# Attention with a stage bias: the first batch from contiguous copies, the later biases from a repeated embedding

## The chip, the cores and the metric

The kernel runs on one core of a Trainium2 chip. The metric is the device time of one execution in microseconds. Three executions of the kernel before took 720.55, 720.83 and 721.34 us, so the median is 720.83 us.

## The reference

For each of 32 batches, x is a 512x512 matrix of fp32 and f another one, which serves as key and as value. A stage number, from 0 to 5, picks one row of a 6x512 table (the embedding) for each batch. What is computed is

```
bias = embed[stage[b]][:, None]            # one number per query row s
q    = x[b] + bias                         # 512 x 512
a    = softmax(q @ f[b].T, axis=-1)        # 512 x 512
out[b] = x[b] + a @ f[b]
```

All of it is in fp32, and the outputs are fp32.

## The kernel before

The work is cut into 128 tiles of 128 query rows, four tiles to a batch. Each fp32 operand of a product is split into a high part, rounded to a shorter format, and a low part, which is the rest. A product is then three groups of four matmuls of 128x128 by 128x512: high with high, low with high, high with low. So each tile c has 12 matmuls of scores (`scores(c)`, into `ps_s`) and 12 of values (`values(c)`, into `ps_o`), all issued from line 575.

The host stores x and f twice, once as they are (`x_p`, `f_p`) and once transposed (`x_t`, `f_t`), so that each load of a batch is one DMA of 1 MB with 8 KB for each partition. The buffers of q, k, v and x hold two batches each, and the load for batch b+2 is issued when the last reader of batch b is through.

For each tile the engines do this. GpSimd (POOL) adds the bias to q (`add_bias`, line 291) and makes the low part of v. ScalarE (ACT) makes the high parts, the exponentials with their row sums (`exponentials`, line 369) and the high part of the transposed probabilities. VectorE (DVE) makes the low parts, the row maxima (`maximum`, line 462), the transposition of the probabilities in 32x32 blocks (`transpose_probabilities`, line 478) and the result (line 490). Between exponential and transposition the probabilities are moved between partitions by four DMAs of 64 KB from one part of SBUF to another (`move_probabilities`, line 184, below "the move of tile c"). All DMAs are issued by SyncE (SP), in the order written in the program, and share one queue.

The order of each engine's work is written by hand. After an opening with its own order come steps, one for each tile: TensorE (PE) does scores(c) and then values(c-3). In the opening PE does scores(0) to scores(3), values(0), values(1), scores(4), and only then the steps. SP's step c moves the probabilities of tile c, issues a load (k of batch b+2 in phase 0, x of batch b and the bias of batch b+2 in phase 1, q in phase 2, v in phase 3) and stores the result of tile c-4.

The bias is made from the stage numbers. Six small DVE instructions (lines 505 to 517) turn them into a one-hot matrix of 6x32. Two matmuls with column 0 of it (lines 644 and 645) give batch 0 its bias on all partitions, in PSUM. A third matmul (line 647), which PE issues between scores(0) and scores(1), gives the bias rows of all 32 batches; ACT copies them to SBUF (`rows_sb`, line 393) ahead of exponentials(0), and SP stores them in a DRAM scratch (line 245). From there each later bias is loaded by a DMA that reads one row of 2 KB for all 128 partitions (lines 249, 263 and 200).

In the opening SP issues: stage numbers, embedding, q piece 0, k pieces 0 to 3, q pieces 1 to 3 (256 KB each, lines 237 to 241), v of batch 0, k of batch 1. Then it waits for `rows_sb`, stores it, waits for the exponential of tile 0, moves tile 0, waits for the store, loads the bias of batch 1 and q of batch 1, waits for the exponential of tile 1 and moves tile 1. A piece of the transposed tensors is a quarter of each partition's 8 KB, so its rows of 2 KB stand 8 KB apart in DRAM.

Of the kernel before, what the change touches and what calls it, by code (L numbers as in the profile page):

```python
# [6 lines left out]
F32 = mybir.dt.float32  # L7
F32R = mybir.dt.float32r
I32 = mybir.dt.int32
ACT = mybir.ActivationFunctionType  # L10
AX = mybir.AxisListType

P = 128
# [16 lines left out]
OPENING_PE = 5  # L30


def attention(nc, x_p, x_t, f_p, f_t, stage, embed, out):
    B, S, D = out.shape
    C = S // P
    N = B * C
    STAGES = embed.shape[0]
# [4 lines left out]

    x_t_rows = x_t.rearrange("b p j n s -> b p j (n s)")
    scratch = nc.dram_tensor("bias_rows", [B, S], F32).ap()

    def sb(name, shape, dt=F32):
        return nc.alloc_sbuf_tensor(name, shape, dt)

    q_sb = sb("q_sb", [P, 2, C, C, P])
    k_sb = sb("k_sb", [P, 2, C, S])
# [18 lines left out]
    o_sb = sb("o_sb", [P, 4, D])  # L71

    bias = sb("bias", [P, 2, C, P])
    rows_sb = sb("rows_sb", [B, S])
    embed_sb = sb("embed_sb", [STAGES, S])
    stage_i = sb("stage_i", [STAGES, B], I32)
    stage_f = sb("stage_f", [STAGES, B])
    wrap = sb("wrap", [STAGES, B])
    onehot = sb("onehot", [STAGES, B])
# [7 lines left out]
    ps_pT = [nc.alloc_psum_tensor(f"ps_pT{n}", [P, C, P], F32) for n in range(2)]  # L87
    ps_bias0 = ps_o[0]
    ps_bias = ps_pT[0]
    ps_rows = ps_o[1]  # L90
    ps_idle = ps_s[3]

    sem = nc.alloc_semaphore
# [6 lines left out]
    bias0_in_psum = sem("bias0_in_psum")  # L100
    bias_in_psum = sem("bias_in_psum")
    probe_ready = sem("probe_ready")
    rows_in_psum = sem("rows_in_psum")
    rows_ready = sem("rows_ready")
    rows_stored = sem("rows_stored")
    bias_loaded = [sem(f"bias_loaded{n}") for n in range(2)]
    first_k_loaded = [sem(f"first_k_loaded{n}") for n in range(C)]
    first_q_loaded = [sem(f"first_q_loaded{n}") for n in range(C)]
# [42 lines left out]
    def load(eng, dst, src, b0, m, loaded):  # L151

        eng.dma_start(dst, src[2 * m + b0, :, :, :]).then_inc(loaded, 16)  # L153
# [11 lines left out]
    with nc.Block() as block:  # L165

        @block.sync
        def _(sp):
            def count(m, value):

                total = m * UNROLL + value
                if not isinstance(m, int):
                    assert value > 0, "a wait in a loop starts at zero or below"
                    sp.compute_val(total)
                return total

            def reach(s, total):
                if not isinstance(total, int) or total > 0:
                    sp.wait_ge(s, total)

            def move_probabilities(m, c):
                if exists(m, c):
                    for a in QUADRANTS:
                        sp.dma_start(pb_sb[Q * a:Q * a + Q, c % 4, :, :], p_sb[:, c % 4, P * a:P * a + P]  # L184
                                     ).then_inc(moved[c % 4], 16)

            def store(m, c):
                if exists(m, c):
                    sp.dma_start(out[2 * m + c // C, P * (c % C):P * (c % C) + P, :], o_sb[:, c % 4, :]
                                 ).then_inc(stored[c % 4], 16)  # L190

            def load_batch(m, c):

                b, phase = c // C, c % C
                if phase == 0 and exists(m, c + 2 * C):
                    load(sp, k_sb[:, b % 2, :, :], f_t, b + 2, m, k_loaded[b % 2])
                if phase == 1 and exists(m, c):
                    load(sp, x_sb[:, b % 2, :, :], x_p, b, m, x_loaded[b % 2])
                if phase == 1 and exists(m, c + 2 * C):
                    sp.dma_start(bias[:, b % 2, :, :], scratch[bass.ds(2 * m + b + 2, 1), :].broadcast_to([P, S])  # L200
                                 ).then_inc(bias_loaded[b % 2], 16)
                if phase == 2 and exists(m, c + 2 * C):
                    load(sp, q_sb[:, b % 2, :, :, :].rearrange("p j n s -> p j (n s)"), x_t_rows, b + 2, m,
                         q_loaded[b % 2])
                if phase == 3 and exists(m, c + 2 * C):
                    load(sp, v_sb[:, b % 2, :, :], f_p, b + 2, m, v_loaded[b % 2])

            def step(m, c):

                phase = c % C  # L210
                pT_before, exp_now, out_now = count(m, c - 3), count(m, c + 1), count(m, c - LAG_STORE + 1)
                k_lo_before, q_before = count(m, c + C - 1), count(m, c - 1 + C - FIRST_Q)
                q_lo_before, v_lo_before = count(m, c + 2), count(m, c + 1)


                if phase == 0 and exists(m, c + 2 * C):
                    reach(klo_done, k_lo_before)
                if phase == 1 and exists(m, c + 2 * C):
                    reach(q_ready, q_before)
                if phase == 2 and exists(m, c + 2 * C):  # L220
                    reach(qlo_done, q_lo_before)
                if phase == 3 and exists(m, c + 2 * C):
                    reach(vlo_done, v_lo_before)
                if exists(m, c - LAG_STORE):
                    reach(out_done, out_now)

                if exists(m, c):
                    reach(pT_done, pT_before)
                    reach(exp_done, exp_now)
                move_probabilities(m, c)  # L230
                load_batch(m, c)
                store(m, c - LAG_STORE)

            sp.dma_start(stage_i[:, :], stage.rearrange("(n b) -> n b", n=1).broadcast_to([STAGES, B])
                         ).then_inc(stage_loaded, 16)
            sp.dma_start(embed_sb[:, :], embed).then_inc(embed_loaded, 16)
            sp.dma_start(q_sb[:, 0, 0, :, :], x_t[0, :, 0, :, :]).then_inc(first_q_loaded[0], 16)
            for n in range(C):
                sp.dma_start(k_sb[:, 0, n, :], f_t[0, :, n, :]).then_inc(first_k_loaded[n], 16)
            for j in range(1, C):  # L240
                sp.dma_start(q_sb[:, 0, j, :, :], x_t[0, :, j, :, :]).then_inc(first_q_loaded[j], 16)
            load(sp, v_sb[:, 0, :, :], f_p, 0, 0, v_loaded[0])
            load(sp, k_sb[:, 1, :, :], f_t, 1, 0, k_loaded[1])
            sp.wait_ge(rows_ready, 1)
            sp.dma_start(scratch, rows_sb[:, :]).then_inc(rows_stored, 16)
            sp.wait_ge(exp_done, 1)
            move_probabilities(0, 0)
            sp.wait_ge(rows_stored, 16)
            sp.dma_start(bias[:, 1, :, :], scratch[1:2, :].broadcast_to([P, S])).then_inc(bias_loaded[1], 16)  # L249
            load(sp, q_sb[:, 1, :, :, :].rearrange("p j n s -> p j (n s)"), x_t_rows, 1, 0, q_loaded[1])  # L250
            sp.wait_ge(exp_done, 2)
            move_probabilities(0, 1)
            load(sp, x_sb[:, 0, :, :], x_p, 0, 0, x_loaded[0])
            sp.wait_ge(exp_done, 3)
            move_probabilities(0, 2)
            load(sp, v_sb[:, 1, :, :], f_p, 1, 0, v_loaded[1])
            sp.wait_ge(exp_done, 4)
            move_probabilities(0, 3)

            sp.wait_ge(qlo_done, C)  # L260
            load(sp, q_sb[:, 0, :, :, :].rearrange("p j n s -> p j (n s)"), x_t_rows, 2, 0, q_loaded[0])
            sp.wait_ge(q_ready, C - FIRST_Q)
            sp.dma_start(bias[:, 0, :, :], scratch[2:3, :].broadcast_to([P, S])).then_inc(bias_loaded[0], 16)
            sp.wait_ge(pool_klo_done, 1)
            sp.wait_ge(klo_done, C - 1)
            load(sp, k_sb[:, 0, :, :], f_t, 2, 0, k_loaded[0])
            sp.wait_ge(vlo_done, C)
            load(sp, v_sb[:, 0, :, :], f_p, 2, 0, v_loaded[0])
            run_steps(sp, step, first=OPENING_SP)
            for n in range(4):  # L270
                sp.wait_ge(stored[n], 16 * N // 4)
# [50 lines left out]
        def _(act):  # L322
# [63 lines left out]
            high_keys(0, 3)  # L386
            high_queries(0, 1)


            act.wait_ge(bias_in_psum, 1)  # L390
            act.activation(bias[:, 0, 2:, :], ps_bias[:, 2:, :], ACT.Copy).then_inc(bias_loaded[0], 16)
            act.wait_ge(rows_in_psum, 1)
            act.activation(rows_sb[:, :], ps_rows[:B, :], ACT.Copy).then_inc(rows_ready, 1)  # L393
            exponentials(0, 0)
            high_queries(0, 2)
            high_values(0, 0)
# [32 lines left out]
        def _(dve):  # L429
# [63 lines left out]
            def step(m, c):  # L493
# [22 lines left out]
            dve.wait_ge(setup_step, 5)  # L516
            dve.tensor_scalar(onehot[:, :], wrap[:, :], own_f[:, 0:1], None, ALU.is_equal
                              ).then_inc(onehot_ready, 1)

            dve.wait_ge(bias0_in_psum, 1)  # L520
            add_first_bias(0, ps_bias0[:, :P])
# [44 lines left out]
        def _(pe):  # L566
# [77 lines left out]
            pe.matmul(ps_bias0[:, :P], columns, embed_sb[:, :P], start=True, stop=True).then_inc(bias0_in_psum, 1)  # L644
            pe.matmul(ps_bias[:, 1:, :], columns, embed_sb[:, P:], start=True, stop=True).then_inc(bias_in_psum, 1)
            scores(0, 0)
            pe.matmul(ps_rows[:B, :], onehot[:, :], embed_sb[:, :], start=True, stop=True).then_inc(rows_in_psum, 1)  # L647
            for c in range(1, C):
                scores(0, c)
            values(0, 0)  # L650
# [28 lines left out]
```

## Time and profile before

| | |
|---|---|
| median of three runs | 720.83 us |
| the profiled execution, device time | 720.29 us |
| its span, first to last instruction | 718.5 us |
| PE busy | 706.5 us (98%), 3083 matmuls |
| DVE, ACT, POOL busy | 73%, 51%, 47% |
| DMA queue of the program, share of 16 engines | 95.5%, 209.58 MB |

Busy time of PE counts a matmul from its start to its modelled end, and neighbours overlap; the mean of one is 391 ns while a new one starts every 227 ns. The rest is read so: an engine that is busy all the time sets the pace, and the places where it sits idle are where another engine or a transfer does. A DMA share near 1 says that the 16 DMA engines have packets in work all the time; beside it the rate in GB/s says how much they carry meanwhile.

### The profile page before, as it was taken

To read this page: it belongs to the slowest core of one execution; us is meant where nothing else is said; L and a number is where in the kernel's file an instruction comes from. 1 tells how busy PE (TensorE), PEld (TensorE's weight loads), DVE (VectorE), ACT (ScalarE), POOL (GpSimd) and SP (SyncE) were. 2 spreads that over 40 slices of the span, in tenths; PEclk is the share of its full clock that TensorE was granted. 3 is DMA by queue.
4 is the path that set the end of the run, shared out by engine and by line. 5 is a ranking of instruction groups with operands and counts; after the bars stand their busy time and mean duration, and the time that the engine had idled before them with its cause. 6 is when DMAs were issued, how large, how long until landed. Compare 5 with 4: busy or idle time off the path is not lost.

```text
span 718.5 us, 11630 instructions
## 1 busy us (share of the span) xinstructions
PE 706.5 (98%) x3083; PEld 581.9 (81%) x3083; DVE 525.7 (73%) x904; ACT 365.9 (51%) x772; POOL 335.1 (47%) x261
## 2 busy tenths in 40 slices
PE   7799999999999999999999999999999999999998
PEld 5588888888888888888888888888888888888886
DVE  4698777777777877777777776777777777677775
ACT  4456455455445545545544554554554455455441
POOL 3574544544543554454545445445435544355520
PEclk9999999999999999999999999999999999999999
DMA  6999999999999999999999999999999999999834
GB/s 242 248 357 353 296 281 310 311 286 328 287 303 300 313 303 283 309 305 301 290 293 327 296 296 305 302 303 302 305 283 313 303 299 285 289 332 283 273 111 173
DMA packets 116006, 209.75 MB, mean 292 GB/s; under 512 B 12914, under 2 KB 78450, under 8 KB 99864
## 3 DMA queue, kind: packets, MB, share of 16 engines
q1 hardware_dynamic: 115992, 209.58, 95.5%
q8 instruction: 6, 0.10, 0.1%
q14 instruction: 8, 0.07, 0.0%
HBM read 142.36 MB, written 33.62 MB: 245 GB/s over the span
## 4 chain that ended last, share of the span: by engine, by line
PE 96%; DMA 2%; SPq 1%; ACT 0%; DVE 0%; issue 0%; DVEq 0%
PE ps_o L575 48%; PE ps_s L575 48%; DMA pb_sb<-p_sb 1%; DMA k_sb<-in_fside_t 1%; SPq L184 1%; PE ps_o L647 0%; DVE o_sb L490 0%; DVE ps_pT L478 0%; ACT p_sb L369 0%; ACT k_hi L344 0%; ACT pT_hi L362 0%; SPq L249 0%; ACT rows_sb L393 0%; ACT q_hi L332 0%; SPq L153 0%
## 5 line engine op out<-in xcount | busy, mean ns | idle before, releaser
L298 POOL TENSOR_TENSOR v_lo<-v_sb,v_hi 128x512 fp32r<-128x512 f32 x128 | 170.4, 1332 | 248.1 <-ACT v_hi L354 247.6
L369 ACT ACTIVATE p_sb<-ps_s,negmax 128x512 f32<-128x512 f32 x128 | 87.9, 687 | 322.4 <-DVE negmax L462 322.4
L291 POOL TENSOR_TENSOR q_sb<-q_sb,bias 128x512 f32<-128x512 f32 x126 | 167.5, 1330 | 104.9 <-DMA q_sb<-in_x_t 104.1
L462 DVE TENSOR_REDUCE negmax<-ps_s 128x1 f32<-128x512 f32 x128 | 88.5, 691 | 156.0 <-PE ps_s L575 156.0
L575 PE MATMUL ps_o<-v_hi,pT_hi 128*128 128x512 f32 x512 | 137.9, 392 | 4.6 <-ACT pT_hi L362 4.6
L575 PE MATMUL ps_s<-k_hi,q_hi 128*128 128x512 f32 x512 | 138.5, 392 | 2.9 <-ACT q_hi L332 2.9
L575 PE MATMUL ps_s<-k_hi,q_lo 128*128 128x512 f32 x512 | 138.2, 391 | 0.0
L575 PE MATMUL ps_o<-v_lo,pT_hi 128*128 128x512 f32 x512 | 137.6, 391 | 0.0
L575 PE MATMUL ps_s<-k_lo,q_hi 128*128 128x512 f32 x512 | 137.4, 390 | 0.0
L575 PE MATMUL ps_o<-v_hi,pT_lo 128*128 128x512 f32 x512 | 137.1, 390 | 0.0
L575 PEld LDWEIGHTS ps_s<-k_hi,q_hi 128*128 128x128 f32 x512 | 96.6, 189 | 24.9 <-ACT q_hi L332 4.0
L575 PEld LDWEIGHTS ps_o<-v_hi,pT_hi 128*128 128x128 f32 x512 | 96.6, 189 | 24.9 <-ACT pT_hi L362 5.0
L575 PEld LDWEIGHTS ps_o<-v_lo,pT_hi 128*128 128x128 f32 x512 | 96.7, 189 | 20.2
L575 PEld LDWEIGHTS ps_s<-k_lo,q_hi 128*128 128x128 f32 x512 | 96.7, 189 | 20.1
L575 PEld LDWEIGHTS ps_s<-k_hi,q_lo 128*128 128x128 f32 x512 | 96.7, 189 | 20.0
L575 PEld LDWEIGHTS ps_o<-v_hi,pT_lo 128*128 128x128 f32 x512 | 96.1, 188 | 20.2 <-DVE pT_lo L440 0.3
L440 DVE TENSOR_TENSOR pT_lo<-ps_pT,pT_hi 128x512 fp32r<-128x512 f32 x128 | 88.4, 691 | 18.1 <-ACT pT_hi L362 9.3
L440 DVE TENSOR_TENSOR k_lo<-k_sb,k_hi 128x512 fp32r<-128x512 f32 x127 | 98.4, 776 | 1.3 <-ACT k_hi L344 1.3
L440 DVE TENSOR_TENSOR q_lo<-q_sb,q_hi 128x512 fp32r<-128x512 f32 x128 | 97.4, 761 | 2.1 <-ACT q_hi L332 2.1
L490 DVE SCALAR_TENSOR_TENSOR o_sb<-ps_o,rowinv,x_sb 128x512 f32<-128x512 f32 x128 | 93.7, 732 | 2.9 <-PE ps_o L575 2.0
L478 DVE STREAM_TRANSPOSE ps_pT<-pb_sb 128x512 f32<-128x512 f32 x128 | 91.8, 717 | 4.8 <-DMA pb_sb<-p_sb 4.7
L344 ACT ACTIVATE k_hi<-k_sb 128x512 fp32r<-128x512 f32 x128 | 79.6, 626 | 5.8 <-DMA k_sb<-in_fside_t 5.8
(33 smaller groups left out, 295.3 us busy)
## 6 DMA issues: line engine op xcount, KB each, us to landing
v_sb<-in_fside SPq DMA_DIRECT2D x32, 1024.0 KB, 8.9
pb_sb<-p_sb SPq DMA_DIRECT2D x512, 64.0 KB, 5.3
x_sb<-in_x SPq DMA_DIRECT2D x32, 1024.0 KB, 8.4
out<-o_sb SPq DMA_DIRECT2D x128, 256.0 KB, 8.7
k_sb<-in_fside_t SPq DMA_DIRECT2D x31, 1024.0 KB, 8.7
q_sb<-in_x_t SPq DMA_DIRECT2D x31, 1024.0 KB, 9.2
bias<-bias_rows SPq DMA_DIRECT2D x31, 256.0 KB, 8.4
q_sb<-in_x_t SPq DMA_DIRECT2D x4, 256.0 KB, 6.2
```

Source lines behind the costliest of these rows:

```text
L184: sp.dma_start(pb_sb[Q * a:Q * a + Q, c % 4, :, :], p_sb[:, c % 4, P * a:P * a + P]).then_inc(moved[c % 4], 16)
L291: pool.tensor_tensor(tile, tile, rows, ALU.add).then_inc(q_ready, 1)
L298: pool.tensor_tensor(v_lo[:, half, n, :], v_sb[:, half, n, :], v_hi[:, half, n, :].bitcast(F32), ALU.subtract).then_inc(vlo_done, 1)
L344: act.activation(k_hi[:, b % 2, n, :], k_sb[:, b % 2, n, :], ACT.Copy).then_inc(khi_done, 1)
L369: act.activation(p_sb[:, c % 4, :], ps_s[c % 4][:, :], ACT.Exp, bias=negmax[:, c % 4:c % 4 + 1], accum_out=rowsum[:, c % 4:c % 4 + 1]).the ...
L440: dve.tensor_tensor(dst, src, hi.bitcast(F32), ALU.subtract).then_inc(done, 1)
L462: dve.reduce_max(negmax[:, c % 4:c % 4 + 1], ps_s[c % 4][:, :], axis=AX.X, negate=True).then_inc(max_done, 1)
L478: dve.transpose(ps_pT[c % 2][:, :, :].rearrange("p c (j r) -> p r c j", r=C), pb_sb[:, c % 4, :, :].rearrange("p r (c u) -> p r c u", u=Q) ...
L490: dve.scalar_tensor_tensor(o_sb[:, c % 4, :], ps_o[c % 2][:, :], rowinv[:, c % 8:c % 8 + 1], x_sb[:, c // C % 2, c % C, :], ALU.mult, ALU. ...
L575: last = pe.matmul(bank, lhs, rhs, start=(i == 0), stop=(i == len(order) - 1))
```

## The change

It has two parts. First, the eight pieces of batch 0 are read from two further inputs, which the host fills with the same numbers, each piece being contiguous (256 KB in a row). Second, the bias of batches 1 to 31 no longer comes from rows that the kernel computes and stores. The host gives the embedding with each of its six rows repeated 128 times (1.5 MB), DVE writes the clamped stage numbers as integers (`stage_clean`), and SP reads the batch's stage number into a register and uses it to pick the 256 KB to load. The third matmul, ACT's copy, the store and the two waits for them go. In the opening, the load of q of batch 1 now stands ahead of the load of its bias.

```diff
-            sp.dma_start(q_sb[:, 0, 0, :, :], x_t[0, :, 0, :, :]).then_inc(first_q_loaded[0], 16)
+            sp.dma_start(q_sb[:, 0, 0, :, :], x_first[0, :, :, :]).then_inc(first_q_loaded[0], 16)
             for n in range(C):
-                sp.dma_start(k_sb[:, 0, n, :], f_t[0, :, n, :]).then_inc(first_k_loaded[n], 16)
+                sp.dma_start(k_sb[:, 0, n, :], f_first[n, :, :]).then_inc(first_k_loaded[n], 16)
             for j in range(1, C):
-                sp.dma_start(q_sb[:, 0, j, :, :], x_t[0, :, j, :, :]).then_inc(first_q_loaded[j], 16)
+                sp.dma_start(q_sb[:, 0, j, :, :], x_first[j, :, :, :]).then_inc(first_q_loaded[j], 16)
...
-            sp.wait_ge(rows_ready, 1)
-            sp.dma_start(scratch, rows_sb[:, :]).then_inc(rows_stored, 16)
             sp.wait_ge(exp_done, 1)
             move_probabilities(0, 0)
-            sp.wait_ge(rows_stored, 16)
-            sp.dma_start(bias[:, 1, :, :], scratch[1:2, :].broadcast_to([P, S])).then_inc(bias_loaded[1], 16)
             load(sp, q_sb[:, 1, :, :, :].rearrange("p j n s -> p j (n s)"), x_t_rows, 1, 0, q_loaded[1])
+            sp.wait_ge(stage_ready, 1)
+            load_bias(0, 1)
...
-            sp.dma_start(bias[:, 0, :, :], scratch[2:3, :].broadcast_to([P, S])).then_inc(bias_loaded[0], 16)
+            load_bias(0, 2)
...
+            def load_bias(m, b):
+                row = sp.value_load(stage_clean[0:1, bass.ds(2 * m + b, 1)], min_val=0, max_val=STAGES - 1)
+                sp.dma_start(bias[:, b % 2, :, :], embed_rows[bass.ds(row, 1), :, :]).then_inc(bias_loaded[b % 2], 16)
...
-                    sp.dma_start(bias[:, b % 2, :, :], scratch[bass.ds(2 * m + b + 2, 1), :].broadcast_to([P, S])
-                                 ).then_inc(bias_loaded[b % 2], 16)
+                    load_bias(m, b + 2)
...
-            act.wait_ge(rows_in_psum, 1)
-            act.activation(rows_sb[:, :], ps_rows[:B, :], ACT.Copy).then_inc(rows_ready, 1)
             exponentials(0, 0)
...
+            dve.tensor_copy(stage_clean[:, :], wrap[0:1, :]).then_inc(stage_ready, 1)
...
             scores(0, 0)
-            pe.matmul(ps_rows[:B, :], onehot[:, :], embed_sb[:, :], start=True, stop=True).then_inc(rows_in_psum, 1)
...
+    x_first = np.ascontiguousarray(x_t[0].transpose(1, 0, 2, 3))
+    f_first = np.ascontiguousarray(f_t[0].transpose(1, 0, 2))
+    embed_rows = np.ascontiguousarray(np.broadcast_to(embed[:, None, :], (embed.shape[0], P, S)))
```

## Rows read from the trace of the kernel before

**Rows 1.** Waits over the whole span: who for whom, us in total, times, longest.

```profile
PE ps_o L575 <- ACT pT_hi L362: 4.6, 1, 4.6
...
PE ps_s L575 <- ACT q_hi L332: 2.9, 1, 2.9
...
PE ps_s L635 <- POOL idle_sb L276: 1.2, 1, 1.2
```

**Rows 2.** Chain that ended last, first 36 us: start us, us, what.

```profile
1.94 5.36 DMA k_sb<-in_fside_t
...
8.52 5.30 PE ps_s L575 x12
13.81 0.98 PE ps_o L647 x2
...
14.82 0.59 ACT rows_sb L393
...
22.13 7.03 DMA pb_sb<-p_sb
...
30.60 4.49 PE ps_o L575 x12
...
40.53 2.72 PE ps_o L575 x12
```

**Rows 3.** Timeline, 0 to 20 us: start us, us, engine line op out<-in [idle before <-releaser].

```profile
3.58 0.79 PE L644 MATMUL ps_o<-embed_sb,onehot 6*128 6x128 f32 x2
...
5.98 0.69 DVE L433 TENSOR_TENSOR q_sb<-q_sb,ps_o 128x512 f32<-128x512 f32 x1 [2.81 <-DMA q_sb<-in_x_t]
...
13.85 0.69 DVE L462 TENSOR_REDUCE negmax<-ps_s 128x1 f32<-128x512 f32 x1 [1.67 <-PE ps_s L575]
...
15.32 0.66 ACT L369 ACTIVATE p_sb<-ps_s,negmax 128x512 f32<-128x512 f32 x1
...
16.10 2.61 SPq L184 DMA_DIRECT2D pb_sb<-p_sb  x4
...
19.38 0.43 SPq L153 DMA_DIRECT2D q_sb<-in_x_t  x1
```

**Rows 4.** Stretches; last two columns: DMA share, GB/s; the one before: PE clock.

```profile
3.00:7.00 4.00, 2.66 (x6) 0.92 (x4) 0.85 (x2) 0.00 (x0) 0.00 (x0) 1.00 0.73 169
4.00:5.00 1.00, 1.00 (x4) 0.51 (x3) 0.00 (x0) 0.00 (x0) 0.00 (x0) 1.00 0.43 80
7.00:8.00 1.00, 0.00 (x0) 0.00 (x0) 0.02 (x1) 0.68 (x2) 0.00 (x0) 1.00 1.06 410
20.00:23.00 3.00, 3.00 (x15) 2.47 (x14) 2.51 (x3) 2.62 (x7) 2.72 (x3) 1.00 0.77 160
25.00:50.00 25.00, 20.44 (x84) 16.50 (x83) 19.16 (x28) 12.11 (x26) 14.79 (x11) 0.93 1.06 326
```

**Rows 5.** DMA issues, 14 to 19 us: KB each, median us from issue to landing.

```profile
pb_sb<-p_sb SPq DMA_DIRECT2D x4, 64.0 KB, 2.2
```

**Rows 6.** Stretch in which PE took up work again after its long wait (columns as rows 4).

```profile
31.00:33.60 2.60, 2.60 (x7) 2.03 (x7) 2.60 (x4) 1.73 (x4) 2.60 (x2) 0.50 1.05 297
```

**Rows 7.** Timeline, 30 to 36 us.

```profile
34.49 0.68 DVE L440 TENSOR_TENSOR q_lo<-q_sb,q_hi 128x512 fp32r<-128x512 f32 x1
...
35.83 0.39 PE L575 MATMUL ps_s<-k_hi,q_lo 128*128 128x512 f32 x1
```

**Rows 8.** SP's waits, 60 to 640 us: for whom, us in total, times, longest.

```profile
SPq L179 <- ACT p_sb L369: 84.7, 95, 1.5
```

**Rows 9.** Timeline of VectorE, 304 to 310 us.

```profile
307.13 0.69 DVE L462 TENSOR_REDUCE negmax<-ps_s 128x1 f32<-128x512 f32 x1 [1.34 <-PE ps_s L575]
```

**Rows 10.** The tile of the bias: form, count, ns min/median/max.

```profile
L200 SPq MOVE bias<-bias_rows x26: 29/29/29, 90.0 to 633.2; - x26
```

**Rows 11.** Timeline, 0 to 3 us: the read of the stage numbers and their first user.

```profile
0.75 0.40 SPq L234 DMA_DIRECT2D stage_i<-in_itok_B  x1
...
2.11 0.17 DVE L507 CAST stage_f<-stage_i 6x32 f32<-6x32 int32 x1 [0.97 <-DMA stage_i<-in_itok_B]
```

More of the change, by code:

```diff
@@ L30, with attention @@
 OPENING_PE = 5
-def attention(nc, x_p, x_t, f_p, f_t, stage, embed, out):
+def attention(nc, x_p, x_t, x_first, f_p, f_t, f_first, stage, embed, embed_rows, out):
     B, S, D = out.shape
@@ L45, in attention @@
     x_t_rows = x_t.rearrange("b p j n s -> b p j (n s)")
-    scratch = nc.dram_tensor("bias_rows", [B, S], F32).ap()
     def sb(name, shape, dt=F32):
@@ L73, in attention @@
     bias = sb("bias", [P, 2, C, P])
-    rows_sb = sb("rows_sb", [B, S])
     embed_sb = sb("embed_sb", [STAGES, S])
     stage_i = sb("stage_i", [STAGES, B], I32)
+    stage_clean = sb("stage_clean", [1, B], I32)
     stage_f = sb("stage_f", [STAGES, B])
@@ L89, in attention @@
     ps_bias = ps_pT[0]
-    ps_rows = ps_o[1]
     ps_idle = ps_s[3]
@@ L102, in attention @@
     probe_ready = sem("probe_ready")
-    rows_in_psum = sem("rows_in_psum")
-    rows_ready = sem("rows_ready")
-    rows_stored = sem("rows_stored")
+    stage_ready = sem("stage_ready")
     bias_loaded = [sem(f"bias_loaded{n}") for n in range(2)]
@@ L669 @@
     f_p = np.ascontiguousarray(f.reshape(B, C, P, D).transpose(0, 2, 1, 3))
-    arrays = {"in_x": x_p, "in_x_t": x_t, "in_fside": f_p, "in_fside_t": f_t,
+    x_first = np.ascontiguousarray(x_t[0].transpose(1, 0, 2, 3))
+    f_first = np.ascontiguousarray(f_t[0].transpose(1, 0, 2))
+    embed = np.ascontiguousarray(inputs["L0_cond_braak_embed"])
+    embed_rows = np.ascontiguousarray(np.broadcast_to(embed[:, None, :], (embed.shape[0], P, S)))
+    arrays = {"in_x": x_p, "in_x_t": x_t, "in_x_first": x_first,
+              "in_fside": f_p, "in_fside_t": f_t, "in_fside_first": f_first,
               "in_itok_B_0_5": np.ascontiguousarray(inputs["itok_B_0_5"]),
-              "in_L0_cond_braak_embed": np.ascontiguousarray(inputs["L0_cond_braak_embed"])}
+              "in_L0_cond_braak_embed": embed, "in_embed_rows": embed_rows}
     args = [nc.dram_tensor(n, a.shape, mybir.dt.from_np(a.dtype), kind="ExternalInput").ap()
```

## The prediction

> **What bounds the kernel now.** I read the engines' shares first: PE is busy 98% of the span. The waits of the whole span then say where the other 2% lies. PE waits in only three places worth naming: 1.2 us for the zeros of its warm-up, 2.9 us for the first q_hi, and once 4.6 us for pT_hi [rows 1]. After the last of these it never waits again, and the chain of waits is nothing but blocks of 12 matmuls, 2.72 us each [rows 2]. So the loop is bound by PE, the change takes nothing from PE in the loop, and whatever it brings comes from the first 36 us. A gain there reaches the end only if it moves the moment at which PE takes up values(1), 30.60 us.
>
> The chain of the opening [rows 2] shows what sets that moment: k piece 0 lands after 5.36 us; scores(0) runs from 8.52 for 5.30 us; the matmul for the bias rows takes 0.98 us at 13.81; ACT copies its result from 14.82 for 0.59 us; then the exponential of tile 0 [rows 3], the move of tile 0 (2.61 us of issuing from 16.10), the loads of bias and q of batch 1 (the latter 0.43 us of issuing from 19.38), the four issues of the move of tile 1, and the last of these, issued at 22.13, lands 7.03 us later. Transposition and pT_hi follow, and PE starts at 30.60. Those 12 matmuls then take 4.49 us instead of 2.72, because the granted clock is 0.50, the lower of the two levels (1.2 GHz), from PE's pause until 33.6 [rows 6].
>
> So removing PE work does not count by itself: it only makes PE wait longer for the move of tile 1. The question at each part is what it does to that landing.
>
> **The change part by part.**
>
> *Matmul and copy removed.* PE is through with scores(0) at 13.82, the row maximum runs 13.85 to 14.54 [rows 3]. The exponential of tile 0 started at 15.32 only because ACT had the copy in front of it. Without it, it starts at 14.54 + 0.02 = 14.56, which is 0.76 us earlier. SP's store of the rows was issued during that wait and its removal adds nothing. scores(1) and all after it start about 0.96 us earlier (14.71 to about 13.75), so the exponential of tile 1 does not hold SP either. **Term 1: -0.76 us** on everything that SP issues from the move of tile 0 on.
>
> *q ahead of the bias, and the register.* The two loads are issued between the moves in either order, so the order costs SP nothing; q goes out at 16.10 + 2.61 + 0.04 - 0.76 = 17.99 us instead of 19.38. New on SP is the register load, X, which no row shows. Below: a register instruction of SP takes 29 ns [rows 10]. Above: a read for which one has to wait until it answers, the DMA of the stage numbers, issued at 0.75 and used at 2.11, so 1.36 us [rows 11]. A read of SBUF into a register must also come back, so I take the upper end, 1.36. Queued behind it on SP are the bias DMA, the move of tile 1 (first issue at 19.86 - 0.76 + 1.36 = 20.46 us instead of 19.86), the x load, the move of tile 2. Does this reach the landing? The four DMAs of the move of tile 0 found a short queue and landed in 2.2 us [rows 5], the last of tile 1 needed 7.03. So 7.03 - 2.2 = 4.8 us of that was queue, behind 1.25 MB of q and bias, and an issue 0.6 us later disappears in it. What counts is when the reads ahead of it begin and how fast they run. They begin 0.76 us earlier. **Term 2: 0**, with 0 to +0.6 as its bounds if the queue did not hide it.
>
> The Trainium skill bears on X by itself: its page "DMA: Bandwidth & Descriptors", section "Latency and other measured facts", puts the floor of a `tensor_load` at about 600 ns. By that X would be 0.6, an estimate from that page, and the move of tile 1 would be issued 0.16 us earlier than before rather than 0.6 later; no run here shows it, and the sum is the same either way.
>
> *Where the bias is read from.* The reads ahead of the move run badly before: from 20 to 23 us the engines are busy for 3 x 0.77 = 2.31 us and carry 3 x 160 = 480 KB. At the rate of 7 to 8 us (410 at 1.06) that is 1.24 us of work, so 1.07 us are lost [rows 4]. It may be that 128 packets of one row of 2 KB get in each other's way, which the repeated embedding would cure; or that reads after a pause start slowly, since the pieces of batch 0, read from quite other addresses, show the same picture (80 GB/s at a share of 0.43 from 4 to 5 us). Bounds 0 and -1.07; I take about a quarter, because the same slowness stands where no row is shared. **Term 3: -0.24 us.**
>
> *Contiguous pieces.* From 3 to 7 us the engines carry 4 x 169 = 676 KB, and from 7 us on, still on the strided pieces, they run at 410 GB/s [rows 4]. So rows 8 KB apart are not slow as such, and the slowness belongs to the beginning. I take **Term 4: 0**. The lower bound is all of it at 410 GB/s: 676/410 = 1.65 us, a gain of 2.35 us. The first q_hi has to wait for the bias in PSUM (3.58 + 0.79 = 4.37 us) and one addition of 0.69 [rows 3], which allows that. Upper bound +0.3, as nothing in the rows lets contiguous reads be slower by more than a spread.
>
> *DVE's extra copy* is one more small instruction of 0.17 us like those before it [rows 11], in the 2.81 us in which DVE waits for q piece 0 [rows 3]: nothing. If q came by the full 2.35 us sooner it would land before that cover is used up, and would still cost at most 0.17.
>
> *The loop.* The bias loads read the same 256 KB each. SP gets X, 31 times in all. SP waits 84.7/95 = 0.89 us for the exponential in each step [rows 8], and DVE, which needs the moved data, sits idle 1.34 us before each maximum [rows 9]. X of 1.36 exceeds the first by 0.47 in one step of four and falls within the second. Nothing.
>
> *The second load_bias in the opening* delays k and v of batch 2 by X on SP; SP is already behind there, but those loads are wanted a batch later. Nothing.
>
> Sum: -0.76 - 0.24 = **-1.0 us**. The profiled execution took 720.29 us (span 718.5), so it would take 719.3. It lay 0.54 us below the median of the runs, so the time to be measured is 720.83 - 1.0 = **719.8 us**. The low clock after the pause stays: PE comes to its wait 0.96 us earlier and leaves it 1.0 us earlier.
>
> **The rivals.**
>
> *B, the opening reads run faster.* If the slowness of 3 to 7 us is one of scattered rows (each of the first two pieces touches all of 1 MB, and the later pieces lie beside rows just read), contiguous pieces cure part or all of it. Against it: the 1 MB loads that follow touch new memory too and show nothing of it. Price: two thirds of 2.35, 1.6 us, and the 1.0 above, so 718.2, between 717.4 and 719.3. All that hangs on scores(0), the moves included, shifts with it, and the queue as well. [...]
>
> *C, the queue ahead of the move of tile 1 shortens by more.* Terms 1 and 3 in full, and less crowding from the x load, which is issued up to 0.6 us later: 2.5 us. PE's pause would shrink from 4.6 to about 3 us and the clock might not fall; that would give 1.77 us more, but q_lo of tile 4, ready at 34.49 + 0.68 = 35.17 [rows 7], is wanted by PE at 35.83, so only 0.66 of it. Together -2.5 to -3.2: 718.0. For it speaks that q is now issued 1.39 us sooner; against it that the bytes are the same.
>
> *D, given back.* From 25 to 50 us the DMA engines are at full share (1.06) [rows 4]; if the transfers there cannot come earlier, PE waits for a later move what it gained: 720.8. Against it: PE never waited there before.
>
> *E, the slower side: the register load.* Its place is SP's step in phase 1. It decides once X exceeds 0.89 + 1.34 = 2.2 us. Then each of 29 batches pays X - 2.2 on the chain from exponential to transposition; at X = 2.5 that is 9 us at most, and as the other three steps of a batch give slack back, rather 1.5 to 9: from 722.3 to 730. Against it: both of my bounds for X lie under 2.2.
>
> **How the numbers follow.** Chances: my forecast 0.48 (718.9 to 720.9, term 3 from 0 to its bound and term 2 up to +0.6), B 0.24, C 0.12, D 0.08, E 0.08. A measurement of this kernel tells about 0.2%, 1.44 us, from no change. Faster by over that: 0.10 of my case, 0.22 of B, 0.11 of C, in all 0.43. Slower by over that: E, 0.08. The rest, 0.49, is within. The range goes from 717.2, below B, to 721.6, which leaves out E and a little of each end.
>
> **What would show it.** Right: in the chain of the opening the exponential of tile 0 follows the maximum at once (about 14.6 us), no matmul between scores(0) and scores(1), and PE takes up values(1) at 29.4 to 29.9 us, again at clock 0.50. Term 4 is wrong if PE's first score matmul starts well before 8.5 us; term 3 if the landing of tile 1's move comes before 28 us. X is read from the gap on SP ahead of the bias DMA. E shows as new waits of DVE for the moved probabilities in the loop. The whole is wrong if PE waits anywhere after 36 us.

## The result, and the profile after

The changed kernel takes 715.37 us (median of 4 runs, 714.94 to 716.57); the kernel before took 720.92 us beside it. The ratio is 0.9928, with a 95% interval of 0.9912 to 0.9944, so 5.2 us faster, between 4.0 and 6.3. That lies outside the predicted range (717.2 to 721.6). The profiled execution took 715.44 us with a span of 713.6 us, 4.9 us less than the span before.

PE's waits over the whole span (who for whom: us in total, times, longest) answer [rows 1]:

```profile
PE ps_o L572 <- ACT pT_hi L361: 1.8, 1, 1.8
...
PE ps_s L632 <- POOL idle_sb L275: 1.1, 1, 1.1
...
PE ps_s L572 <- ACT k_hi L343: 0.9, 1, 0.9
...
PE ps_s L572 <- ACT q_hi L331: 0.5, 1, 0.5
```

The wait of 2.9 us for the first q_hi is down to 0.5, with 0.9 for k_hi beside it. The long wait ahead of values(1) fell from 4.6 to 1.8 us, but that alone is not the gain: PE also arrives there 2.5 us sooner. The chain that ended last (start us, us, what) answers [rows 2]:

```profile
2.39 4.75 DMA k_sb<-in_fside_first
...
7.85 4.79 PE ps_s L572 x11
12.66 0.70 DVE negmax L458
13.39 0.79 ACT p_sb L368 x2
...
17.50 0.48 SPq L191
18.02 0.19 SPq L191
...
18.49 0.36 SPq L192
...
20.79 3.08 DMA pb_sb<-p_sb
...
25.30 4.61 PE ps_o L572 x12
...
46.26 2.96 PE ps_o L572 x12
```

PE takes up values(1) at 25.30 instead of 30.60 us, 5.30 sooner. The 12 matmuls after it take 4.61 us instead of 4.49, and one block later takes 2.96 instead of 2.72: 5.30 - 0.12 - 0.24 = 4.94 us, the whole difference of the spans. Going back along the chain, the exponential of tile 0 starts at 13.39 instead of 15.32, 1.93 us sooner: scores(0) ends at 12.64 instead of 13.81 (1.17), and nothing of ACT stands between maximum and exponential any more (0.76, term 1 of the prediction). The last DMA of tile 1's move is issued at 20.79 instead of 22.13 (1.34 sooner), and it lands after 3.08 us instead of 7.03 (3.95 sooner). 1.34 + 3.95 = 5.29. Three quarters of the gain lie in the time from issue to landing of this one transfer.

Two stretches of the changed kernel answer [rows 4], one answers [rows 6] (last three columns: PE clock, DMA share, GB/s):

```profile
3.00:7.00 4.00, 3.43 (x7) 1.21 (x5) 2.21 (x5) 1.15 (x2) 0.00 (x0) 1.00 0.91 332
20.00:23.00 3.00, 3.00 (x15) 2.49 (x14) 1.46 (x3) 1.92 (x5) 1.23 (x1) 1.00 1.13 356
26.00:29.00 3.00, 3.00 (x9) 2.32 (x8) 3.00 (x4) 1.44 (x3) 2.96 (x2) 0.50 1.01 328
```

From 3 to 7 us the engines carry 332 GB/s at a share of 0.91, where it was 169 at 0.73; from 20 to 23 us 356 at 1.13, where it was 160 at 0.77. The rate rises by far more than the busy share: both slow stretches of the kernel before are gone. The PE clock still falls to its lower level (0.50) after a pause of only 1.8 us.

The register load, which no row before showed, in the view of its tile (form, count, ns min/median/max):

```profile
L191 SPq TENSOR_LOAD <-stage_clean x31: 264/280/483, 17.5 to 651.7; - x31
```

With the register instructions around it SP needs 1.05 us from the end of issuing q (16.85 + 0.59 = 17.44) to the start of the bias DMA (18.49). In the loop the gap between the x load and the bias load is 0.85 us (SP's timeline below), where it was 0.19 before (the x load issued from 306.20 to 306.68, the bias at 306.87). So X is about 1.0 us in the opening and 0.66 in the loop.

```profile
301.95 0.49 SPq L150 DMA_DIRECT2D x_sb<-in_x  x1
303.29 0.33 SPq L192 DMA_DIRECT2D bias<-in_embed_rows  x1
```

### The profile page after: what moved, and what is told of

Its sections match the earlier page's. It is cut to its first block, busy times and chain, and to the rows that moved or that the text cites. A ratio compares the mean times of both kernels' runs of the same rounds, so it can differ in the third digit from the quotient of the medians.

```text
span 713.6 us, 11755 instructions
## 1 busy us (share of the span) xinstructions
PE 705.8 (99%) x3081; PEld 581.5 (81%) x3081; DVE 525.6 (74%) x905; ACT 368.5 (52%) x771; POOL 336.6 (47%) x261
## 4 chain that ended last, share of the span: by engine, by line
PE 97%; DMA 1%; SPq 1%; DVE 0%; ACT 0%; issue 0%; DVEq 0%
PE ps_o L572 49%; PE ps_s L572 48%; DMA k_sb<-in_fside_first 1%; SPq L181 1%; DMA pb_sb<-p_sb 0%; ACT p_sb L368 0%; DVE o_sb L486 0%; DVE ps_pT L474 0%; SPq L191 0%; DVE negmax L458 0%; ACT k_hi L343 0%; ACT pT_hi L361 0%; SPq L150 0%; SPq L192 0%; SPq L240 0%
## 5 line engine op out<-in xcount | busy, mean ns | idle before, releaser
L290 POOL TENSOR_TENSOR q_sb<-q_sb,bias 128x512 f32<-128x512 f32 x126 | 170.5, 1354 | 120.1 <-DMA q_sb<-in_x_t 117.2
L436 DVE TENSOR_TENSOR q_lo<-q_sb,q_hi 128x512 fp32r<-128x512 f32 x128 | 94.8, 741 | 1.7 <-ACT q_hi L331 1.6
L361 ACT ACTIVATE pT_hi<-ps_pT 128x512 fp32r<-128x512 f32 x128 | 76.0, 594 | 31.3 <-DVE ps_pT L474 30.5
```

The source lines that it names most:

```text
L290: pool.tensor_tensor(tile, tile, rows, ALU.add).then_inc(q_ready, 1)
L361: act.activation(pT_hi[:, c % 2, :, :], ps_pT[c % 2][:, :, :], ACT.Copy).then_inc(phi_done, 1)
L436: dve.tensor_tensor(dst, src, hi.bitcast(F32), ALU.subtract).then_inc(done, 1)
```

## The experiments

The theory after the result: the two slow stretches are two different things. (a) Scattered pieces read slowly, contiguous ones do not (P). (b) The queue ahead of tile 1's move shortened; this may come from the 128 copies (S: many reads of one row hold up the queue), from the order of q and bias (O), or just from the earlier start of everything. Each kernel below was timed in five rounds beside the kernel before; "saved" is (1 - ratio) x 720.9 us, and its interval in brackets comes from that of the ratio.

### One part at a time

`pieces_only` is the kernel before with the eight pieces read from contiguous inputs, as in the change (the first of its three changed lines is shown):

```diff
-            sp.dma_start(q_sb[:, 0, 0, :, :], x_t[0, :, 0, :, :]).then_inc(first_q_loaded[0], 16)
+            sp.dma_start(q_sb[:, 0, 0, :, :], x_first[0, :, :, :]).then_inc(first_q_loaded[0], 16)
...
```

> Before, with only the eight pieces of batch 0 read from contiguous copies. If the contiguous reads are faster in themselves (P), scores(0) ends about 1.2 us sooner, as in the changed kernel (12.64 against 13.81 us), and PE takes up values(1) about 1.2 us sooner than 30.60: 719.7. If the start of reading is slow whatever the layout (the prediction's term 4), nothing moves: 720.9. If the landing of tile 1's move is held by what stands in the queue and not by when it is issued (S or O below), scores(0) ends sooner but values(1) does not: 720.9 with a longer pause of PE.

Measured: 719.12 us, ratio 0.9979 (0.9971 to 0.9988), 1.5 us saved (0.9 to 2.1). The chain of its opening:

```profile
1.94 3.10 DMA k_sb<-in_fside_first
6.26 5.31 PE ps_s L575 x12
11.57 0.98 PE ps_o L647 x2
12.58 0.59 ACT rows_sb L393
...
20.17 7.00 DMA pb_sb<-p_sb
...
28.61 4.37 PE ps_o L575 x12
```

k piece 0 lands after 3.10 us instead of 5.36, scores(0) starts at 6.26 instead of 8.52, and PE takes up values(1) 2.0 us sooner. This was the fastest of the eleven executions (718.18 to 720.37 us), so it shows more than the median gain. P holds. The landing still takes 7.00 us: the queue moved as a whole and did not get shorter. This part explains nothing of it.

`bias_only` is the changed kernel with the pieces read from the strided tensors again (the same lines the other way round).

> The changed kernel with the eight pieces read from the strided tensors again. If the two parts add up and the pieces are worth 1.2 us, 716.6, with scores(0) ending at 13.8 us and the move of tile 1 landing within 3.5 us of its last issue. If the pieces did nothing, 715.4. If the short queue ahead of the move of tile 1 came from the earlier start of all reads, the landing takes about 7 us again and the time is 719 to 720.

Measured: 717.82 us, ratio 0.9961 (0.9946 to 0.9976), 2.8 us saved (1.7 to 3.9), with single runs from 715.76 to 719.98. The two parts give 1.5 + 2.8 = 4.3 us; the whole change gave 5.2, and the intervals overlap. The landing is short, as in the changed kernel:

```profile
20.75 3.10 DMA pb_sb<-p_sb
...
25.28 4.60 PE ps_o L572 x12
```

So the short queue belongs to the second part. The profiled execution was the fastest of the six, and its strided pieces came at 238 GB/s from 3 to 7 us, better than the 169 of the kernel before, so that scores(0) ended at 12.6 us and not at the expected 13.8; the contiguous ones came at 292 to 359 in the eleven profiles that have them. With contiguous pieces the chain has k piece 0 landed between 4.88 us (`bias_first`) and 7.14 us (the changed kernel), with strided ones at 7.23 and 7.29 (`bias_only`, before): what contiguous pieces bring differs from execution to execution, and why was not found.

### Which property of the second part

`one_row` takes the 128 copies away and leaves the rest:

```diff
-                sp.dma_start(bias[:, b % 2, :, :], embed_rows[bass.ds(row, 1), :, :]).then_inc(bias_loaded[b % 2], 16)
+                sp.dma_start(bias[:, b % 2, :, :], embed[bass.ds(row, 1), :].broadcast_to([P, S])).then_inc(bias_loaded[b % 2], 16)
```

> The changed kernel, but each bias load reads one row of 2 KB for all 128 partitions (from the embedding itself, chosen by the register), as before, instead of 128 copies. S (many reads of one row hold up the queue): the stretch of 20 to 22 us drops below 250 GB/s, the last DMA of tile 1's move takes 2 us or more longer than 3.1 us to land, PE takes up values(1) at 27 us or later: 717.4 or more. O (what counted is that q no longer stands behind the bias, or the start of the reads): no difference, 715.4, values(1) at 25.3.

Measured: 715.32 us, ratio 0.9926 (0.9913 to 0.9938), the same as with the copies (the intervals leave room for 1.5 us either way). Landing 3.52 us, values(1) at 25.10, where the changed kernel has 25.30. In this place S is wrong: with q in front, no gain of the repeated embedding can be seen.

`bias_first` puts the old order back:

```diff
-            load(sp, q_sb[:, 1, :, :, :].rearrange("p j n s -> p j (n s)"), x_t_rows, 1, 0, q_loaded[1])
             sp.wait_ge(stage_ready, 1)
             load_bias(0, 1)
+            load(sp, q_sb[:, 1, :, :, :].rearrange("p j n s -> p j (n s)"), x_t_rows, 1, 0, q_loaded[1])
```

> The changed kernel with the bias of batch 1 loaded ahead of q of batch 1, as before. O (the order made the queue short): the landing of tile 1's move grows from 3.1 towards 7 us and the time to 718 or more. S: the order does nothing, since both transfers stand ahead of the move either way: 715.4 within 0.5.

Measured: 716.77 us, ratio 0.9940 (0.9927 to 0.9953), 0.9 us of the saving lost (the expectation had 2.6 or more for O, under 0.5 for S; it falls between). The intervals of the two kernels overlap, so by time alone this loss is not clear of noise; the traces are: landing 5.04 us instead of 3.08, PE's pause 3.9 us instead of 1.8, values(1) taken up at 26.42 instead of 25.30. The order matters, but with the copies it costs only a part of what was to be explained. That left the kernel before itself as the place to try the order.

`before_q_first` is the kernel before with one swap. Two readings stand against each other: the scratch row reads slowly wherever it stands (Z), or what hurts is a small read at the head of a queue that has run empty (H).

```diff
             move_probabilities(0, 0)
+            load(sp, q_sb[:, 1, :, :, :].rearrange("p j n s -> p j (n s)"), x_t_rows, 1, 0, q_loaded[1])
             sp.wait_ge(rows_stored, 16)
             sp.dma_start(bias[:, 1, :, :], scratch[1:2, :].broadcast_to([P, S])).then_inc(bias_loaded[1], 16)
-            load(sp, q_sb[:, 1, :, :, :].rearrange("p j n s -> p j (n s)"), x_t_rows, 1, 0, q_loaded[1])
```

> The kernel before with one swap: q of batch 1 is loaded ahead of the bias of batch 1 (from the scratch). Z (the scratch row, just written and read by all 128 partitions, reads slowly wherever it stands): the last DMA of tile 1's move still needs 6 us or more, since it stands behind the bias on each engine; 720 to 721. H (what hurts is the first read after a pause of the queue, and a small bias at the head leaves the engines out of step): with q at the head the bias reads at 84 to 100 ns a packet and the landing drops to 3 to 4 us; PE takes up values(1) at 27.5 or sooner: 718 or less.

Measured: 716.79 us, ratio 0.9947 (0.9934 to 0.9960), 3.8 us saved (2.9 to 4.8). One line moved gives nearly three quarters of what the whole change gives. (In this profile PE takes up values(1) at 27.41 us, 3.2 sooner than before; 0.3 of the saving comes from the clock, see the part on the clock below.) Its waits, and the stretch that answers [rows 4]:

```profile
PE ps_o L575 <- ACT pT_hi L362: 1.4, 1, 1.4
...
PE ps_s L575 <- DVE q_lo L440: 0.8, 1, 0.8
```

```profile
20.00:23.00 3.00, 3.00 (x15) 2.46 (x15) 2.53 (x3) 2.62 (x7) 2.70 (x3) 1.00 0.90 317
```

SP's issues stand at the same times as before (the move of tile 0 from 16.07, the move of tile 1 from 19.83), the bytes are the same, and the rate from 20 to 23 us doubles from 160 to 317 GB/s. PE pauses 1.4 us, and here its clock does not fall. H holds, Z does not: the scratch row reads well enough behind q.

`row_first` crosses the two: the changed kernel with the bias first (the diff of `bias_first`) and from one row (the diff of `one_row`).

> The changed kernel with the bias of batch 1 ahead of q, and each bias read from one row of the embedding by all 128 partitions. Against the run with the bias first from 128 copies (716.8, landing 5.0 us). Z: a row of an input is not slow, so the same, 716.8. H with one row (128 reads of one row by 16 engines that start together on an empty queue): the landing grows to 7 us, values(1) at 28 us, 718.5 or more.

Measured: 718.98 us, ratio 0.9970 (0.9959 to 0.9981), 2.2 us worse than `bias_first`, clear of the intervals. Its chain:

```profile
20.70 6.68 DMA pb_sb<-p_sb
...
28.81 4.38 PE ps_o L572 x12
```

and the stretch from 17 to 20 us, in which the read at the head of the queue begins: first `row_first`, then `bias_first`.

```profile
17.00:20.00 3.00, 3.00 (x15) 2.49 (x14) 2.56 (x4) 2.63 (x7) 3.00 (x3) 1.00 0.49 55
```

```profile
17.00:20.00 3.00, 3.00 (x15) 2.49 (x14) 2.85 (x5) 2.63 (x6) 3.00 (x3) 1.00 0.54 150
```

The bias load itself, from issue to landing (the last number, us), again first `row_first`, then `bias_first`:

```profile
bias<-in_L_cond_braak_embed SPq DMA_DIRECT2D x1, 256.0 KB, 5.3
bias<-in_embed_rows SPq DMA_DIRECT2D x1, 256.0 KB, 2.4
```

This closes the square. At the head of an empty queue a load of one row for all partitions is slow (tile 1's move lands after 6.7 us) and one of 128 copies is better (5.0). Behind 1 MB of q both are harmless (3.5 and 3.1). The change removed the slow read twice over, by order and by copies. From `row_first` at 2.2 us saved, the copies alone reach 4.3 and the order alone 5.3; of the landing time the copies take off 1.6 us and the order 3.2. No run reads one row ahead of q in a queue that is still full, so that the queue must be empty, and not only that the bias stands ahead of q, is not shown. What the rows show is that the engines are busy and carry little (0.49 of their time for 55 GB/s). That the 16 engines, which set out together there, stand in each other's way at one row, and come out of step so that the slowest of them sets the landing, fits this, but is only argued.

### The terms of the sum, one by one

`copy_kept` puts the third matmul and ACT's copy back into the changed kernel; their result is not used.

> The changed kernel with the third matmul and its copy on ACT ahead of the first exponential put back, their result unused and not stored. Term 1 of the prediction: the exponential of tile 0 starts 0.76 us after the end of the maximum instead of at once, and all of SP's work behind it shifts; PE takes up values(1) 0.8 us later: 716.1. If the landing is held by something else, less than 0.4.

Measured: 715.60 us, ratio 0.9931 (0.9915 to 0.9947), single runs 714.4 to 718.2. No difference from 0.9928 can be seen, but a loss of 0.76 us would be within the noise. In its timeline the exponential is held up as expected:

```profile
11.26 0.69 DVE L464 TENSOR_REDUCE negmax<-ps_s 128x1 f32<-128x512 f32 x1 [0.31 <-PE ps_s L578]
...
12.72 0.66 ACT L372 ACTIVATE p_sb<-ps_s,negmax 128x512 f32<-128x512 f32 x1
```

The maximum ends at 11.95 and the exponential starts at 12.72, 0.77 us later (0.03 in the changed kernel). So the 0.76 us of term 1 are there. The total cannot say whether they reach the end, the less as the clock stayed up in this profile and fell in that of the changed kernel; the trace says something. The pieces came early in this execution (scores(0) ended at 11.2 us against 12.6), so the exponential, in spite of the copy, started 0.67 us sooner than in the changed kernel, and still values(1) started only 0.14 sooner (25.16 against 25.30). In `one_row` 0.67 us sooner at the exponential became 0.20. With the bias behind q, most of such a shift is lost ahead of PE; what takes it up was not found.

`fixed_row` takes the register load out and gives each batch the bias of stage 0, so its output is not the reference's:

```diff
-                row = sp.value_load(stage_clean[0:1, bass.ds(2 * m + b, 1)], min_val=0, max_val=STAGES - 1)
-                sp.dma_start(bias[:, b % 2, :, :], embed_rows[bass.ds(row, 1), :, :]).then_inc(bias_loaded[b % 2], 16)
+                sp.dma_start(bias[:, b % 2, :, :], embed_rows[0:1, :, :]).then_inc(bias_loaded[b % 2], 16)
```

> The changed kernel without the register load: every batch gets the bias of stage 0, so the output is not the reference's. It shows what X costs. By the trace, 1.05 us of SP between the issue of q and that of the bias in the opening: the move of tile 1 is issued 1.05 us sooner, and since its landing was 3.1 us and not 7, about half to all of it reaches PE: 714.0 to 715.0. In the loop nothing. If X cost something in the loop too, 713 or less.

Measured: 716.16 us, ratio 0.9938 (0.9925 to 0.9952), so no faster than with the load, and slower than the 714.0 to 715.0 expected. The last DMA of the move is issued at 19.04 us, 1.75 sooner than in the changed kernel (about 0.95 of it is the missing load, 0.80 an earlier exponential), and lands after 4.56 us instead of 3.08: at 23.60 instead of 23.87. The transfer's wait takes up most of the difference, as term 2 said. Nor is there a cost of X in the loop: by the intervals the load costs at most 0.8 us in all.

### Two versions that go further

SP sits idle for 7.8 us in the changed kernel before the exponential of tile 0. `early_loads` issues q and bias of batch 1 there:

```diff
+            load(sp, q_sb[:, 1, :, :, :].rearrange("p j n s -> p j (n s)"), x_t_rows, 1, 0, q_loaded[1])
+            sp.wait_ge(stage_ready, 1)
+            load_bias(0, 1)
             sp.wait_ge(exp_done, 1)
             move_probabilities(0, 0)
-            load(sp, q_sb[:, 1, :, :, :].rearrange("p j n s -> p j (n s)"), x_t_rows, 1, 0, q_loaded[1])
-            sp.wait_ge(stage_ready, 1)
-            load_bias(0, 1)
```

> The changed kernel with q and the bias of batch 1 issued before SP waits for the exponential of tile 0 (SP sits idle there for 7.8 us), so that only moves are issued between 13.4 and 19 us. If the pause of PE is made by SP's issues and the reads ahead of tile 1's move, both go: no pause ahead of values(1) or one under 0.5 us, so about 2 us less; and if the clock then does not fall, 0.7 to 1.8 us more: 712 to 713.5. If the moves of tile 0 now come late behind the loads instead, PE pauses ahead of values(0), and the time is 715 or more.

Measured: 712.41 us, ratio 0.9881 (0.9866 to 0.9895), 8.6 us saved, 3.4 more than the change. The pause ahead of values(1) is gone; one of 1.6 us stands ahead of values(0) instead, because tile 0's move now lands late, behind the loads. The clock stays up.

```profile
21.47 5.79 PE ps_o L572 x24
27.25 5.44 PE ps_s L572 x24
```

`early_bias` moves only the register load and the bias ahead of that wait, `early_q` only the load of q.

> The changed kernel with only the register load and the bias of batch 1 issued while SP still waits for the exponential of tile 0; q of batch 1 stays between the moves of tile 0 and 1. SP then has 1.05 + 0.36 + 0.04 us less to do ahead of tile 1's move. If both the issue time and the reads ahead decide the landing: the move lands about 1.4 us sooner, PE's pause of 1.8 us ahead of values(1) shrinks under 0.5 us, and the moves of tile 0 are not held up behind q as in the run with both loads early: 711.5 to 713. If PE's gain there is given back because q comes no sooner, 715.

Measured: 713.95 us, ratio 0.9905 (0.9890 to 0.9920), 6.8 us saved. Tile 1's move is issued from 17.41 instead of 18.89, but its transposition starts at 23.51 instead of 23.89, only 0.38 us sooner. That q, read after a pause of the queue, sets the landing fits this and was not tested. A pause of 1.4 us stays. The expectation (under 0.5 us, 711.5 to 713) was too good.

> The changed kernel with q of batch 1 issued before SP waits for the exponential of tile 0, and the register load and bias where they were, between the moves of tile 0 and 1. Against the run with both early (712.4, PE's pause of 1.6 us ahead of values(0)): 256 KB less stand ahead of tile 0's move, and the two moves no longer follow each other at once. If these hold up tile 0's move, the pause shrinks to under 1 us: 711 to 712.2. If the 1 MB of q alone makes it late: 712.4 as before. If the later bias holds up POOL or tile 1's move: 713 or more.

Measured: 712.66 us, ratio 0.9883 (0.9868 to 0.9899), not to be told from `early_loads`. PE's waits over the whole span:

```profile
PE ps_s L632 <- POOL idle_sb L275: 1.1, 1, 1.1
PE ps_s L572 <- ACT k_hi L343: 0.4, 1, 0.4
PE ps_s L572 <- DVE q_lo L436: 0.3, 1, 0.3
PE ps_s L572 <- ACT q_hi L331: 0.3, 1, 0.3
```

The pause is under 1 us, as expected; in fact there is none. But the median lies above the expected 711 to 712.2, though its interval reaches into it. The profile shows where the pause of `early_loads` went: PE comes out of scores(3) 0.8 us later (the last group of matmuls starts at 19.54 us instead of 18.77), waits 0.3 us for q_lo and meets smaller gaps, and is at the same place at 32.8 us (32.78 against 32.70). One block of values then lasts 2.98 instead of 2.72 us.

### What the gain is made of

`pieces_and_swap` is the kernel before with the diffs of `pieces_only` and `before_q_first`, and nothing else.

> The kernel before with two edits only: contiguous pieces, and q of batch 1 loaded ahead of the bias. The third matmul, ACT's copy, the store, the scratch and its waits stay; no register, no repeated embedding. If the gain of the change is pieces plus order, the two edits add up: 720.9 - 1.9 - 4.2 = 714.8, with at most 0.8 back for the copy, so 714.8 to 715.8, the time of the whole change. If the way in which the bias is made and read matters beyond the order, 717 or more.

Measured: 714.55 us, ratio 0.9917 (0.9903 to 0.9931), 6.0 us saved (5.0 to 7.0), in line with 1.5 + 3.8, and no less than the whole change (5.2, 4.0 to 6.3). The third matmul, the copy, the store, the scratch, the two waits: all are still there. Taking them out, reading stages into a register and repeating the embedding added, all together, nothing that can be measured; by the two intervals it is at most 0.7 us. PE's pause in its profile:

```profile
PE ps_o L575 <- ACT pT_hi L362: 1.8, 1, 1.8
```

| kernel | median us | ratio | landing of tile 1's move, us | PE's pause ahead of values(1), us |
|---|---|---|---|---|
| before | 720.9 | 1 | 7.03 | 4.6 |
| changed | 715.37 | 0.9928 | 3.08 | 1.8 |
| pieces_only | 719.12 | 0.9979 | 7.00 | 4.8 |
| bias_only | 717.82 | 0.9961 | 3.10 | 1.8 |
| one_row (q first, one row) | 715.32 | 0.9926 | 3.52 | 2.2 |
| bias_first (128 copies) | 716.77 | 0.9940 | 5.04 | 3.9 |
| row_first (one row) | 718.98 | 0.9970 | 6.68 | 6.0 |
| before_q_first | 716.79 | 0.9947 | about 4.2 | 1.4 |
| pieces_and_swap | 714.55 | 0.9917 | about 4.4 | 1.8 |
| early_loads | 712.41 | 0.9881 | not on the chain | none |

(The two values marked "about" are the median landing time of the moves issued from 17 to 22 us; the others are of the last one, from the chain.)

## Why the prediction was wrong

The frame was right: the loop is PE's, all gain comes from the opening, and it goes through the landing of tile 1's move. Two terms were mis-sized.

**Term 3 and the order of the loads** is the main step that failed. The prediction saw the slow stretch from 20 to 23 us, priced it in busy time of the engines (at most 1.07 us), took 0.24, and said of the order only that it "costs SP nothing". The landing shortened by 3.95 us. Two things were missed. The order counted, not through SP but through what stands at the head of an empty queue: 3.8 us by itself in the kernel before. And a slow read at the head costs more than its own excess of engine time, 3.95 us of landing against 1.07. Why it does stays open: that the move, which waits for all 16 engines, lands when the slowest of them is through is argued and not shown. The share and rate averaged over the engines do not show that; the 4.8 us of queue that the prediction computed from [rows 2] and [rows 5] did show it. The bias and q are 1.31 MB, 3.2 us at the 410 GB/s of [rows 4]. Counted only from the issue of q at 19.38 [rows 3], 2.75 us of that had passed when the move's last DMA was issued, so 0.5 us of the 4.8 was explained. The sum was never closed, and it should have been.

**Term 4**, the contiguous pieces, was taken as 0 and is 1.5 us (0.9 to 2.1). The argument that rows 8 KB apart read at 410 GB/s from 7 us on was true of the later pieces and did not carry over to the first two. That the later ones are fast because they lie beside rows just read, as rival B had it, fits this and was not tested by itself. Rival B had a price of 1.6 us on top of the 1.0, and was given 0.24. The Trainium skill's row on HBM row pitch ("DMA: Bandwidth & Descriptors", "Latency and other measured facts"), with figures for pitches of 512 KiB and more, advises to pad the pitch or to lay tiles out contiguously. No run here tried such pitches; at 8 KB the traces point the same way, with 161 to 238 GB/s strided and 292 to 359 contiguous.

**Term 1** was right in size in its own place: with the copy the exponential starts 0.77 us after the maximum, without it 0.03. That all of it would reach the end is not borne out: with the copy put back no loss can be seen, `pieces_and_swap`, which has it, is no slower, and once the bias stands behind q 0.67 us at the exponential moved values(1) by 0.14 to 0.20. In the old order it would have counted more: in `pieces_only` the exponential starts 2.2 us sooner and values(1) 2.0.

**Term 2**, nothing for the register load, held, by `fixed_row`. X was 1.0 us in the opening and 0.66 in the loop, between the bounds of 0.03 and 1.36, and not at the upper end that was taken. The move of tile 1 was therefore issued 0.97 us sooner than before (18.89 instead of 19.86), not 0.6 later. The Trainium skill's floor for a `tensor_load` ("DMA: Bandwidth & Descriptors", "Latency and other measured facts") gave an estimate of 0.6; in the loop the trace agrees with its 0.66 of SP's time, while the instruction itself shows 264 to 483 ns, which lies below that floor. Rival E, which needed 2.2 us, was far off. Its sign, new waits of DVE for moved probabilities, did appear (24.0 us in 26 places of the changed kernel), but the register load is not their cause: `fixed_row`, without it, has 11.0 us in 12 places, `early_q`, with it, 1.4 in 3, and the kernel time does not follow them.

**The clock** fell again, as forecast. Its price was put at 1.77 us with only 0.66 of it to be had back; where the pause was 1.4 us and the clock stayed up (`before_q_first`), PE then waited 0.8 us for q_lo, the limit that the prediction named. From taking up values(1) to the end of scores(5) PE needs 9.93 us before (30.60 to 40.53) and 10.08 in the changed kernel (25.30 to 35.38), where the clock falls; with the clock up it needs 9.60 in `before_q_first` (27.41 to 37.01) and 9.65 in `copy_kept` (25.16 to 34.81). A clock that stays up is thus worth 0.3 to 0.5 us here. It flatters `copy_kept` by that much against the changed kernel, and changes none of the other readings above.

Rival B and the main sign of rival C came true at once: the queue ahead of tile 1's move shortened by 3.95 us. C had other causes for it, terms 1 and 3 in full and a later x load, and the runs show the order instead. The prices of the two were kept apart as alternatives, while nothing in the profile makes them exclude each other: B's 1.6 and C's 2.5 to 3.2 add to 4.1 to 4.8, near the 5.2 measured. The range of the prediction ended 3.6 us below the kernel before for want of that case.

## What to carry to other kernels

When a transfer lands late, account for its whole wait: bytes ahead of it over the best rate seen, and what is left over is a fault to be found and not a spread. Where, as here, the DMA queue has run empty, try a large load in front and a small one, above all a row read for all partitions, behind it; better still, issue the next loads while the queue is still full. Before a way of computing something is replaced, try the order alone: one line moved gave 3.8 of the 5.2 us here.

## What the runs showed of the hardware

- A DMA that reads one row of 2 KB for 128 partitions was slow at the head of an empty queue: from 17 to 20 us 55 GB/s at a share of 0.49 and 5.3 us to its landing; with 128 copies 150 GB/s at 0.54 and 2.4 us. Behind 1 MB of other reads no difference could be measured (715.3 against 715.4 us).
- Pieces with rows of 2 KB that stand 8 KB apart, read first, came at 161 to 238 GB/s from 3 to 7 us; contiguous ones at 292 to 359.
- The granted clock fell to the lower level after a pause of PE of 1.79 us in the profile of the changed kernel. It did not after 1.77 (`pieces_and_swap`, mean granted clock 1.0), 1.7 (`copy_kept`), 1.6 (`early_loads`) and 1.4 us (`before_q_first`). `copy_kept` spreads from 714.4 to 718.2 us, and the clock is not the reason: its slowest execution has a mean granted clock of 1.0. The reason was not found.
- In the changed kernel DVE waited 24.0 us in 26 places for moved probabilities, where it had waited once before (4.7 us), and PE shows no wait after 36 us; one block of its loop lasted 0.24 us longer than the others. PE takes up values(c) three steps behind scores(c), which leaves room for such waits.
